# Routing before the attention units: gates first, one-hot matmuls for the slots, expert tiles ahead of the units, sums in the output

## The chip, the cores and the metric

The kernel runs on one core of one Trainium2 chip. The metric is the device time of one execution in microseconds (us), the median of several runs. The core has a matrix engine (PE), a vector engine (DVE), an activation engine (ACT), a general engine that also issues indirect transfers (POOL), and SP, which here only issues transfers. Each engine takes its instructions in the order written; semaphores join them.

## What is computed

The block takes x of 4 x 512 tokens with 256 channels, normalizes each token, and adds two branches to x: a differential attention and a mixture of experts.

```python
xn = _layernorm(x, axis=-1)
x = x + _L0_attn_ref(xn, ...) + _L0_ffn_ref(xn, ...)
# attention: 16 heads of 8 channels (two queries and keys each), values of 16
qkv = x @ Wqkv
lam = exp(dot(lambda_q1, lambda_k1)) - exp(dot(lambda_q2, lambda_k2)) + LAMBDA_INIT
A1 = _causal_sdpa(q1, k1, v); A2 = _causal_sdpa(q2, k2, v)
diff = A1 - lam * A2
diff = (1.0 - LAMBDA_INIT) * diff / sqrt(mean(diff * diff) + EPS)
return diff.transpose(0, 2, 1, 3).reshape(Bx, Tx, Cfull) @ Wproj
# experts: 8 of them, each token goes to its best two
gate_weights = softmax(x @ Wg + bg); topv, topi = top_k(gate_weights, 2)
h = gelu(x @ W1[e] + b1[e]); h = gelu(h @ W2[e] + b2[e])      # 256 -> 512 -> 512
out = sum over the two experts of topv * (h @ W3[e] + b3[e])   # 512 -> 256
```

## The kernel before

Attention is cut into 32 units (4 batches x 4 head groups x 2). A unit makes its scores twice on PE: "A" (line 1070) for the maxima that DVE takes (line 819), and "B" (line 1086), transposed, which ACT turns into exponentials (line 729); POOL masks the diagonal blocks (line 555), PE multiplies with the values ("V", line 1109) and turns the rows back ("o", line 1117). The queries and keys are split into three bf16 parts (part 0 on ACT, line 702; the rest and part 1 on DVE, lines 852 and 857; part 2 on POOL, line 521), stacked in DRAM (line 414) and loaded per unit into a ring of four (lines 383 and 385).

The experts work on 39 tiles of 128 slots; each tile belongs to one expert, a token takes one slot at each of its two experts, and the spare slots point to rows behind the 2048 tokens. A tile gathers its rows (POOL, line 578), is turned ("x", line 1140), goes through three layers (lines 1150, 1160, 1177; GELU on ACT, line 739), and its rows are added to the DRAM tensor `sums` by an indirect accumulating transfer (POOL, line 591). W1 and W2 of a tile's expert are loaded by SP two tiles and one tile ahead.

The order is written out by hand. In each unit slot PE follows the string `ORDER = "AB2B2ABmx2B2AB1AVA3o"`, in which the digits are the layers of one tile. `FIRST_TILE_UNIT = 4`: units 0 to 3 carry no tile, the 28 units 4 to 31 carry tiles 0 to 27, and the 11 tiles 28 to 38 run alone behind the units. Also behind the units stand the projection of the attention (line 1259) and its four accumulating transfers of 512 KB each (line 653), which alternate with the scatters of the tail tiles, each waiting for the one before. At the end `sums` is copied to `out` (line 467).

Ahead of the units stands a prologue. Per batch PE turns the normalized rows (line 1057; the rows themselves are made on DVE, line 802), makes the four groups of queries and keys (line 1192), and then the values and gates (line 1205). So the last gates come at the end of the prologue. The routing then runs on DVE (lines 899 to 939) between the maxima of units 0 and 1, and its result, which token and weight stands in which slot, is written to DRAM by 32 indirect scatters on POOL (line 547), in portions between the masks of units 0 to 2; it is read back in unit 3, where the first gathers start.

## Time and profile before

| what | value |
|---|---|
| three runs | 750.09 us median (749.69 to 751.78) |
| profiled execution | 750.98 us, of it 749.2 us span |
| busy in the span | PE 620.6, DVE 379.4, ACT 379.6, POOL 304.2 us |
| prologue to the first "B" of unit 0 | 99.2 us |
| units 0 to 3 (no tile) | 89.8 us |
| units 4 to 31 (a tile in each) | 419 us |
| eleven tail tiles, projection, adding | 132.4 us |
| copy of `sums` to `out` | 8.8 us |

The stages were cut where unit 0's and unit 4's first "B" start, where unit 31's rows are turned, and where the last transfer is issued. The profiled execution is 0.9 us above the median; its span leaves 1.8 us of it outside. A stage's limit has to be read from that stage: PE is 83% busy over the span, but 97% in the fourth row and about half in the third.

### The profile page before, as it was taken

The numbers are of one execution on the slowest core, as the hardware profiler recorded it, in microseconds if no ns is written. First come the engines' busy times: TensorE is split into PE (matmuls) and PEld (weight loads), VectorE is DVE, ScalarE is ACT, GpSimd is POOL, SyncE is SP. The second block draws the span as 40 slices with busy tenths as digits, with TensorE's granted clock in tenths as the row PEclk, the third lists the DMA queues.
The fourth block names the chain that finished last, engine by engine and source line by source line (L and its number), as shares of the span: only waits on it lengthen the run. The fifth ranks groups of instructions, "written<-read, shape, count | busy, mean of one in ns | idle before, by whom it ended". The sixth has DMA issues, their size and how long they took to land.

```text
span 749.2 us, 17322 instructions
## 1 busy us (share of the span) xinstructions
PE 620.6 (83%) x4894; PEld 435.0 (58%) x4895; DVE 379.4 (51%) x1538; ACT 379.6 (51%) x786; POOL 304.2 (41%) x441
## 2 busy tenths in 40 slices
PE   2991634666999999999999999999998888799592
PEld 1560211123676666666766676677666667698591
DVE  4752772553665666666656666666566114322000
ACT  2340230334677767767776677677756634222120
POOL 6341127573435444445354354353543442132221
PEclk9996855555999999999999999999999999899787
DMA  5444277502554564456445644554454436476654
GB/s 177 97 106 136 64 262 237 144 22 54 179 141 123 162 185 132 122 173 176 127 123 171 174 131 131 171 170 126 124 177 130 108 106 197 128 196 177 127 134 126
DMA packets 69517, 107.59 MB, mean 144 GB/s; under 512 B 9243, under 2 KB 31739, under 8 KB 69398
## 3 DMA queue, kind: packets, MB, share of 16 engines
q1 hardware_dynamic: 57430, 94.30, 40.3%
q0 software_dynamic: 10944, 12.49, 10.2%
q10 hardware_dynamic: 1104, 0.32, 0.2%
q8 instruction: 19, 0.31, 0.2%
q14 instruction: 20, 0.16, 0.1%
HBM read 90.82 MB, written 20.14 MB: 148 GB/s over the span
## 4 chain that ended last, share of the span: by engine, by line
PE 54%; DMA 14%; issue 10%; POOL 6%; ACT 6%; DVE 4%; SPq 3%; ACTq 1%; POOLq 1%; DVEq 0%
PE bank L1160 13%; PE bank L1109 8%; PE bank L1150 8%; PE bank L1177 6%; PE bank L1086 5%; PE bank L1070 5%; DMA xg<-xn_rows,idx 5%; ACT pt L729 4%; DMA sums<-ybuf,token_i 3%; DMA sums<-x_all 3%; PE bank L1192 3%; POOL slot_rows L547 2%; DVE masked_scores L819 2%; PE bank L1140 2%; SPq L383 2%
## 5 line engine op out<-in xcount | busy, mean ns | idle before, releaser
L819 DVE CUSTOM_DVE_ANT_0 masked_scores<-bank,mask_row 128x128 bf16<-128x128 f32 (+3 forms) x512 | 224.9, 486 | 113.7 <-PE bank L1070 109.5
L729 ACT ACTIVATE pt<-bank 128x512 f32<-128x512 f32 x320 | 173.7, 594 | 165.2 <-PE bank L1086 136.5
L1160 PE MATMUL bank<-hT,weights 128*128 128x128 f32 x1248 | 174.5, 289 | 0.0
L1160 PEld LDWEIGHTS bank<-hT,weights 128*128 128x128 f32 x1248 | 155.7, 199 | 21.0 <-issue 20.9
L555 POOL TENSOR_SCALAR_AFFINE_SELECT pt<-pt 128x512 f32<-128x512 f32 x128 | 80.0, 637 | 144.8 <-ACT pt L729 72.2
L739 ACT ACTIVATE hT<-bank,b12T 128x128 f32<-128x128 f32 x312 | 86.0, 380 | 79.9 <-PE bank L1160 73.9
L1109 PE MATMUL bank<-pt,v_unit 128*32 128x512 f32 (+3 forms) x1024 | 82.3, 461 | 13.6 <-issue 12.6
L1070 PE MATMUL bank<-k_ring,q_ring 48*128 48x128 bf16 (+3 forms) x512 | 66.9, 322 | 29.1 <-DVE mx L819 28.4
L1086 PE MATMUL bank<-q_ring,k_ring 51*128 51x384 bf16 (+3 forms) x512 | 66.4, 319 | 20.1 <-ACT pt L729 15.6
L1150 PE MATMUL bank<-xT,weights 128*128 128x128 f32 x624 | 80.7, 284 | 0.0
L1150 PEld LDWEIGHTS bank<-xT,weights 128*128 128x128 f32 x624 | 74.3, 195 | 6.3 <-issue 6.3
L1177 PE MATMUL bank<-weights,hT 128*128 x312 | 77.6, 392 | 0.0
L591 POOL DMA_INDIRECT sums<-ybuf,idx x28 | 45.1, 1609 | 75.2 <-DVE ybuf L972 73.5
L972 DVE TENSOR_SCALAR ybuf<-bank,slot_sb 128x256 f32<-128x256 f32 x39 | 18.8, 483 | 95.7 <-PE bank L1177 95.7
L1109 PEld LDWEIGHTS bank<-pt,v_unit 128*32 128x32 f32 x1024 | 29.0, 113 | 59.1 <-issue 55.2
L1177 PEld LDWEIGHTS bank<-weights,hT 128*128 128x128 f32 x312 | 57.1, 193 | 7.5
L1070 PEld LDWEIGHTS bank<-k_ring,q_ring 48*128 48x128 bf16 x512 | 18.3, 97 | 66.5 <-DVE mx L819 33.7
L947 DVE COPY outT<-bank 128x512 f32<-128x512 f32 x32 | 22.1, 692 | 61.0 <-PE bank L1109 61.0
L591 POOL DMA_INDIRECT sums<-ybuf,token_i x11 | 17.5, 1591 | 71.7 <-DVE ybuf L972 37.5
L1086 PEld LDWEIGHTS bank<-q_ring,k_ring 51*128 51x128 bf16 x512 | 21.3, 96 | 39.8 <-ACT pt L729 29.7
L729 ACT ACT_TABLE_LOAD x28 | 35.9, 1283 | 15.7 <-PE bank L1086 12.2
L819 DVE DVE_READ_ACCUMULATOR2_ANT mx<- 128x1 f32 x512 | 42.3, 83 | 0.0
(152 smaller groups left out, 609.2 us busy)
## 6 DMA issues: line engine op xcount, KB each, us to landing
weights<-in_L_ffn_W SPq DMA_DIRECT2D x39, 1024.0 KB
weights<-in_L_ffn_W SPq DMA_DIRECT2D x47, 512.0 KB
q_stack<-weights SPq DMA_DIRECT2D x16, 192.0 KB, 2.8
k_stack<-weights SPq DMA_DIRECT2D x16, 192.0 KB, 2.8
q_ring<-q_stack SPq DMA_DIRECT2D x64, 48.0 KB
k_ring<-k_stack SPq DMA_DIRECT2D x64, 48.0 KB
x_all<-in_L_attn_x SPq DMA_DIRECT2D x4, 512.0 KB, 8.6
q_ring<-q_stack SPq DMA_DIRECT2D x64, 32.0 KB
```

What stands on the lines that cost most here:

```text
L555: pool.affine_select(out=diag, in_=diag, compare_op=ALU.is_ge, fill=0.0, base=0, pattern=[[0, 4], [1, P]], channel_multiplier=-1).then_inc ...
L591: pool.indirect_dma_start(out=sums, out_offset=bass.IndirectOffsetOnAxis(ap=tokens, axis=0), in_=ybuf[:, q, :], in_offset=None, compute_op ...
L729: act.activation(pt[:, g, s, :], B_BANKS[s][:, :], ACT.Exp, scale=SCALE).then_inc(exp_done, 1)
L739: ins = act.activation(hT[layer][:, q, c, :], L_BANKS[layer][:, c * P:(c + 1) * P], ACT.Gelu, bias=b12T[:, bass.ds((layer * NE + e) * HC + ...
L819: ins = dve.tensor_tensor_reduce(out=masked_scores[:, s, at:at + w], in0=A_BANKS[s][:, at:at + w], in1=mask_row[:, T - w:T], scale=1.0, sc ...
L1070: mm = pe.matmul(A_BANKS[s][:, at:at + w], q_ring[rows, r, j, t * P:(t + 1) * P], k_ring[rows, r, j, 0:w], start=True, stop=True)
L1086: mm = pe.matmul(B_BANKS[s][:, at:at + w], k_ring[rows, r, j, kb * P:(kb + 1) * P], q_ring[rows, r, j, kb * P:T], start=True, stop=True)
L1109: mm = pe.matmul(T_BANK[32 * hh:32 * hh + 32, kb * P:T], v_unit[:, r // 2, kb, hh, :], pt[:, m, s, at:at + T - kb * P], start=(v == 0), st ...
L1150: mm = pe.matmul(L_BANKS[0][:, c * P:(c + 1) * P], w1_now[:, q, k * H + c * P:k * H + (c + 1) * P], xT[:, q, k, :], start=(k == 0), stop=( ...
L1160: mm = pe.matmul(L_BANKS[1][:, c * P:(c + 1) * P], w2_now[:, q, k * H + c * P:k * H + (c + 1) * P], hT[0][:, q, k, :], start=(k == 0), sto ...
L1177: mm = pe.matmul(y, hT[1][:, q, k, :], w3_sb[:, bass.ds((e * HC + k) * D, D)], start=False, stop=(k == HC - 1))
L1192: mm = pe.matmul(bank[2 + n % 2][:, :], wqk_heads[:, k, f, :], xnT[:, b % 2, k, :], start=(k == 0), stop=(k == KC - 1))
```

## The change

Five things change.

- Prologue: PE does turning and gates of all four batches first, then the 16 groups of queries and keys, in four banks instead of two. The routing steps on DVE stand between the steps of those groups. Part 1 goes from DVE to ACT, the normalized rows of batches 1 to 3 from DVE to POOL, and the ring loads of units 0 and 1 from SP to ACT's queue.
- Routing: instead of 32 scatters, DVE marks each entry's slot in one-hot tables (one comparison of 4096 columns, six operations of 1280 columns, all bf16, against counting patterns that POOL writes), and 32 matmuls of 128x240 add them up into the slots' tokens and weights.
- Tiles: `LEAD = 2`. Tiles 0 and 1 run ahead of unit 0, unit u carries tile u+2, and five tiles (34 to 38) are left behind the units.
- Sums: `sums` is `out` itself. SP starts it as a copy of x; the scatter has a bound of 2047 and leaves rows above it out, so spare slots need no rows behind. The closing copy is gone.
- Projection: batches 0 and 1 are turned and projected in units 30 and 31 in the place of the "A" scores that those no longer have, batches 2 and 3 in the tail; the four accumulating transfers stand at the end of unit 31, and ahead of the scatters of tiles 34, 35 and 38. Each is waited for at once, and so is each scatter of the tail.

W3 is loaded at the start and no longer in unit 1.

```diff
-    EARLY = [range(f * NG // 4, (f + 1) * NG // 4) for f in range(4)]
+
+    LEAD = 2
+    SLOTS_HI = NT + 1
...
-    slot_rows = scratch("slot_rows", [P * (NT + 1), 2], F32)
-    sums = scratch("sums", [N + P, D], F32)
+    sums = out.rearrange("b t d -> (b t) d")
     bias_rows = scratch("bias_rows", [3, NE, D], BF16)
...
+
+            for u in range(-LEAD, 0):
+                slot(-1, u % 4)
...
+
         def tile_of(i, r):
-            return 4 * i + (r - FIRST_TILE_UNIT)
-        TAIL_TILES = range(UNITS - FIRST_TILE_UNIT, NT)
+            return 4 * i + (r + LEAD)
+        TAIL_TILES = range(UNITS + LEAD, NT)
...
-                if b == 1:
-                    for k in range(4):
-                        sp.wait_ge(stacked[k], 16 * 2 * 2)
-                    sp.wait_ge(minus_in, 16 * 8)
-                    for u in range(3):
-                        load(0, u)
-            put_max(0, 0)
                 sp.wait_ge(stacked[k], 16 * 2 * B)
+            sp.wait_ge(rt, RT_STEPS)
+            load_w1(0, 0)
+            load_w2(0, 0)
+            load_w1(1, 1)
+            sp.dma_start(sums[0:N], x_rows).then_inc(sums_in, 16)
+            sp.wait_ge(bias_saved, 16)
+            sp.wait_ge(b3_cleared, 1)
+            sp.dma_start(b3_sb[0:3, :], bias_rows.rearrange("c e n -> c (e n)")).then_inc(b3_in, 16)
+            load(0, 2)
...
-                if in_head(i) and r == 0:
-                    sp.dma_start(sums[0:N], x_rows).then_inc(sums_in, 16)
-                    sp.dma_start(sums[N:], x_rows[0:P]).then_inc(sums_in, 16)
-                if in_head(i) and r == 1:
-                    sp.wait_ge(bias_saved, 16)
-                    sp.wait_ge(lg_ready, TT)
-                    sp.wait_ge(v_copied, TT)
-                    sp.wait_ge(xn_saved, 16 * 2)
...
+                load_w1(j + 2, r % 2, j + 1)
+                load_w2(j + 1, (r + 1) % 2, j + 1)
+                if not (before_units(i) or in_tail(i) and r > 0):
             unit_loop(sp, slot)
@@ -464,9 +481,7 @@
-            sp.dma_start(out.rearrange("b (p t) d -> (b p) (t d)", p=P // B),
-                         sums[0:N].rearrange("(p t) d -> p (t d)", p=P)).then_inc(out_saved, 16)
-            sp.wait_ge(out_saved, 16)
+            sp.wait_ge(sums_in, 16)
...
+            def norm_rows(t):
+                pool.tensor_scalar(xn_all[:, t, :], x_all[:, t, :], mv[:, t, 0:1], rstd[:, t:t + 1],
+                                   ALU.subtract, ALU.mult).then_inc(xn_ready[t // KB], 1)
+            pool.iota(iota_lo, pattern=[[1, P], [0, 2 * TT]], base=0, channel_multiplier=0,
+                      allow_small_or_imprecise_dtypes=True).then_inc(iotas, 1)
+            for b in range(1, B):
+                pool.wait_ge(scales_ready, b + 1)
+                for t in range(b * KB, (b + 1) * KB):
+                    norm_rows(t)
+            pool.iota(iota_hi, pattern=[[1, SLOTS_HI], [0, 2 * TT]], base=0, channel_multiplier=0,
+                      allow_small_or_imprecise_dtypes=True).then_inc(iotas, 1)
...
             def scatter_add(tokens, q):
                 pool.indirect_dma_start(out=sums, out_offset=bass.IndirectOffsetOnAxis(
                     ap=tokens, axis=0), in_=ybuf[:, q, :], in_offset=None,
-                    compute_op=ALU.add).then_inc(added, 16)
+                    compute_op=ALU.add, bounds_check=N - 1, oob_is_err=False).then_inc(added, 16)
...
+            def add_projected(b):
+                pool.wait_ge(proj_read, 2 * (b + 1))
+                pool.dma_start(sums[b * T:(b + 1) * T].rearrange("(t p) d -> p t d", p=P),
+                               proj_rows[:, b * KB:(b + 1) * KB, :], accum_op=ALU.add).then_inc(proj_added, 16)
+                pool.wait_ge(proj_added, 16 * (b + 1))
...
+            pool.wait_ge(tokens_ready, 1)
+            pool.wait_ge(xn_saved, 16 * (B + 1))
+            for j in range(3):
+                gather(j, j)
+            pool.wait_ge(sums_in, 16)
...
-                if not in_head(i):
-                    gather(tile_of(i, r) + 3, (r + 3) % 4)
...
                 if j + 3 < NT:
                     pool.wait_ge(xT_ps, j + 2)
                     gather_rows(token_i[:, j + 3:j + 4], (j + 3) % 2)
                 if j == TAIL_TILES[0]:
                     difference(LAST, 3)
-                if 0 <= b < B:
-                    pool.wait_ge(proj_read, KB * (b + 1))
-                    pool.dma_start(sums[b * T:(b + 1) * T].rearrange("(t p) d -> p t d", p=P),
-                                   proj_rows[:, b * KB:(b + 1) * KB, :], accum_op=ALU.add).then_inc(proj_added, 16)
-                    pool.wait_ge(proj_added, 16 * (b + 1))
+                    add_projected(1)
+                if j == TAIL_TILES[1]:
+                    add_projected(2)
+                if j == TAIL_TILES[4]:
+                    add_projected(3)
                 scatter_add(token_i[:, j:j + 1], j % 2)
+                pool.wait_ge(added, 16 * j + 16)
+                if j + 2 < NT:
+                    pool.sem_inc(rows_free, 1)
...
+            for n in range(4 * B):
+                part_0(n)
+                if n >= 1:
+                    part_1(n - 1)
...
+                if 8 <= n < 11:
+                    load_ring(act, 0, 0, (2 * (n - 8), 2 * (n - 8) + 1))
+                if 11 <= n < 14:
+                    load_ring(act, 0, 1, (2 * (n - 11), 2 * (n - 11) + 1))
...
+            def mark_slots():
+                do(dve.tensor_tensor(slot_onehot, iota_lo, lo_b[:, :].unsqueeze(1).to_broadcast([P, P, 2 * TT]),
+                                     ALU.is_equal))
...
+                do(dve.tensor_copy(block_b[:, :], block_f[:, :, :].rearrange("p c t -> p (c t)")))
+                do(dve.tensor_tensor(tile_values[:, 0], iota_hi, over_tiles(hi_b[:, :]), ALU.is_equal))
+                do(dve.tensor_scalar(tile_values[:, 1], tile_values[:, 0], row_no[:, 0:1], None, ALU.mult))
+                do(dve.tensor_tensor(tile_values[:, 2], tile_values[:, 0], over_tiles(block_b[:, :]), ALU.mult))
...
+            def mark_weights():
+                for k in range(3):
+                    ins = dve.tensor_tensor(tile_values[:, 3 + k], tile_values[:, 0],
+                                            over_tiles(wt_parts[:, k, :]), ALU.mult)
...
+                v = SLOT_BANK[:, 0:6 * SLOTS_HI].rearrange("p (v h) -> p v h", v=6)
...
+                do(dve.tensor_reduce(slot_sb[:, :, 1], v[:, 3:6].rearrange("p v h -> p h v"), X, ALU.add))
+                dve.tensor_copy(token_i[:, :], token_f[:, 1, :]).then_inc(tokens_ready, 1)
...
+
+            def queries_and_keys(n):
+                if n >= 4:
+                    pe.wait_ge(rest_ready, n - 3)
+                for k in range(KC):
+                    mm = pe.matmul(QK_BANKS[n % 4][:, :], wqk_heads[:, k, n % 4, :], xnT[:, n // 4, k, :],
+                                   start=(k == 0), stop=(k == KC - 1))
+                mm.then_inc(qk_ps, 1)
+
+            def slots():
+                pe.wait_ge(values_ready, 1)
+                for c in range(2 * TT):
+                    mm = pe.matmul(SLOT_BANK[:, 0:6 * SLOTS_HI],
+                                   slot_onehot[:, :, c], tile_values[:, :, :, c].rearrange("p v h -> p (v h)"),
+                                   start=(c == 0), stop=(c == 2 * TT - 1))
+                mm.then_inc(slots_ps, 1)
+            for b in range(B):
+                transposes(b)
+                values_and_gates(b)
+            pe.wait_ge(wqk_turned, 2 * KC)
+            for n in range(4 * B):
+                queries_and_keys(n)
+                if n == 4:
+                    pe.wait_ge(lg_ready, TT)
+                    ranks()
+                if n == 14:
+                    slots()
...
-                        scores(i + (r + 2) // 4, (r + 2) % 4, next(a))
+                    if what == "A":
+                        g = next(a)
+                        if not (in_tail(i) and r >= 2):
+                            scores(i + (r + 2) // 4, (r + 2) % 4, g)
+                        elif g == 0:
+                            turn_differences(r - 2)
+                        elif g == NG - 1:
+                            project(r - 2)
...
+                if j == TAIL_TILES[0]:
+                    turn_differences(2)
+                if j == TAIL_TILES[2]:
+                    turn_differences(3)
+                if j == TAIL_TILES[0]:
+                    project(2)
+                if j == TAIL_TILES[2]:
+                    project(3)
```

On PE, the start of the prologue. Before, line 1057 turns a batch, 1192 makes queries and keys, 1205 values and gates (the first batch and the start of the second are shown):

```order
L1057 MATMUL bank<-ident,xn_all 128x128 [waits xn_ready]
L1057 MATMUL bank<-ident,xn_all 128x128 x7
L1192 MATMUL bank<-weights 128x512 [waits xnT_ready,wqk_turned]
L1192 MATMUL bank<-weights 128x512 x3
L1192 MATMUL bank<-weights 128x512 [waits rest_ready]
L1192 MATMUL bank<-weights 128x512
L1192 MATMUL bank<-weights 128x512 [waits rest_ready]
L1192 MATMUL bank<-weights 128x512
L1057 MATMUL bank<-ident,xn_all 128x128 [waits xnT_ready,xn_ready]
L1057 MATMUL bank<-ident,xn_all 128x128 x7
L1205 MATMUL bank<-weights 128x264 x6
L1205 MATMUL bank<-weights 128x264 [waits lg_ready]
```

After, the end of the fourth batch's gates (line 1346; names of tiles are those of the memory that is reused), the first groups of queries and keys (line 1354) and the ranks (lines 1279, 1282) between them:

```order
L1346 MATMUL bank<-xg_words,pt 128x264 [waits lg_ready]
L1346 MATMUL bank<-xg_words,pt 128x264
L1370 MATMUL bank<-ident,b 128x64 [waits w_in]
L1354 MATMUL bank<-pt,hT_all 128x512 [waits wqk_turned]
L1354 MATMUL bank<-pt,hT_all 128x512 x7
L1354 MATMUL bank<-pt,hT_all 128x512 [waits rest_ready]
L1354 MATMUL bank<-pt,hT_all 128x512
L1279 MATMUL bank<-oh,below 128x128 [waits oh_ready,lg_ready]
L1282 MATMUL bank<-oh,onesb 128x120
L1282 MATMUL bank<-oh,onesb 128x112
```

The gates of all batches moved ahead of the first group of queries and keys, and the ranks stand behind the fifth.

On SP, the end of what is issued ahead of the units. Before, the first row of maxima, normalized rows, and the start of `sums`; the waits for the routing (`rt`) come after:

```order
L391 DMA q_ring<-mT 3x2x512 [waits mT_done]
L391 DMA q_ring<-mT 3x2x512
L425 DMA xn_rows<-xn_all 128x256 [waits xn_ready]
L426 DMA xn_rows<-xn_all 128x16x256
L428 DMA bias_rows<-weights 8x3x256 [waits bias_parts]
L434 DMA sums<-in_L_attn_x 32x16384 [waits stacked2,stacked3,stacked1,stacked0]
L435 DMA sums<-in_L_attn_x 16x2048
L383 DMA q_ring<-q_stack 24x1x1024
L385 DMA k_ring<-k_stack 24x1024
```

After, the waits behind the last stacks, and W1 and W2 of tile 0 and W1 of tile 1 (line 357 reads the tile's expert, lines 428 and 435 load):

```order
L357 TENSOR_LOAD texp [waits stacked3,stacked2,rt,stacked1,stacked0]
L357 ISA x2
L428 ISA
L428 DMA w_now<-in_L_ffn_W 128x2x512
L357 TENSOR_LOAD texp
L357 ISA x2
L435 ISA
L435 DMA w_now<-in_L_ffn_W 128x4x512
L357 TENSOR_LOAD texp
L357 ISA x2
L428 ISA
L428 DMA w_now<-in_L_ffn_W 128x2x512
```

The wait for `rt` now stands ahead of everything that SP issues for tiles 0 and 1; right behind these rows come the start of the sums and unit 2's ring loads, as the diff has them.

On POOL, the tail. Before, line 578 gathers a tile's rows, 591 scatters, 653 adds a batch's projection:

```order
L578 DMA xg<-xn_rows,token_i 128x256 [waits xT_ps]
L653 DMA sums<-x_all 128x4x256 [waits added,proj_read]
L591 DMA sums<-ybuf,token_i 2176x256 [waits y_ready,proj_added]
L578 DMA xg<-xn_rows,token_i 128x256 [waits xT_ps]
L653 DMA sums<-x_all 128x4x256 [waits added,proj_read]
L591 DMA sums<-ybuf,token_i 2176x256 [waits y_ready,proj_added]
L578 DMA xg<-xn_rows,token_i 128x256 [waits xT_ps]
L653 DMA sums<-x_all 128x4x256 [waits added,proj_read]
L591 DMA sums<-ybuf,token_i 2176x256 [waits y_ready,proj_added]
```

After, from the last scatter of the loop (lines 591, 604 and 610 in the same roles, 576 to 587 the last head difference):

```order
L604 DMA out<-ybuf,idx 2048x256 [waits y_ready]
L610 DMA out<-x_all 128x4x256 [waits added,proj_read]
L591 DMA xg_words<-xn_rows,token_i 128x256 [waits xT_ps,proj_added]
L576 TENSOR_TENSOR d_all<-a 128x4x64 [waits norm_done]
L581 TENSOR_TENSOR squares<-d_all 128x256 [waits diff_done]
L584 TENSOR_TENSOR squares<-squares 128x16x8 [waits pool_step]
L584 TENSOR_TENSOR squares<-squares 128x16x4 [waits pool_step]
L584 TENSOR_TENSOR squares<-squares 128x16x2 [waits pool_step]
L587 TENSOR_TENSOR ssq<-squares 128x4x4 [waits pool_step]
L610 DMA out<-x_all 128x4x256 [waits proj_read]
L604 DMA out<-ybuf,token_i 2048x256 [waits y_ready,proj_added]
L591 DMA xg_words<-xn_rows,token_i 128x256 [waits added,xT_ps]
```

The projected sums moved nearer to the units' end, and stand between fewer scatters.

## Rows read from the trace of the kernel before

**Rows 1.** Stages: start:end, length; busy us of each engine; clock, DMA share, GB/s.

```profile
0.00:16.70 16.70, 2.23 (x9) 1.78 (x11) 8.10 (x36) 4.14 (x11) 12.21 (x34) 1.00 0.64 198
16.70:99.20 82.50, 56.89 (x224) 30.93 (x226) 47.34 (x172) 21.14 (x44) 20.85 (x21) 0.85 0.40 105
99.20:189.00 89.80, 48.20 (x314) 17.53 (x308) 42.56 (x186) 27.24 (x50) 49.33 (x64) 0.56 0.47 142
189.00:608.00 419.00, 406.07 (x3630) 284.78 (x3626) 254.65 (x1081) 295.83 (x586) 186.41 (x292) 1.00 0.51 147
608.00:740.40 132.40, 107.18 (x725) 99.95 (x725) 26.80 (x66) 31.23 (x95) 35.39 (x30) 0.91 0.58 145
740.40:749.20 8.80, 0.00 (x0) 0.00 (x0) 0.00 (x0) 0.00 (x0) 0.00 (x0) 0.52 0.66 238
```

**Rows 2.** Timeline of PE: start, us; where unit 4 starts and unit 31 ends.

```profile
188.86 0.38 PE L1086 MATMUL bank<-q_ring,k_ring 51*128 51x512 bf16 x2
...
606.99 0.38 PE L1117 MATMUL bank<-ident,outT 128*128 128x128 f32 x2
```

**Rows 3.** Timeline of the prologue: normalized rows, a batch turned.

```profile
9.25 1.38 DVE L802 TENSOR_SCALAR xn_all<-x_all,mv,rstd 128x256 f32<-128x256 f32 x4
...
13.47 1.97 PE L1057 MATMUL bank<-ident,xn_all 128*128 128x128 f32 x8
```

**Rows 4.** Timeline: first and last of 36 ring loads, then one group's parts.

```profile
43.69 0.88 SPq L383 DMA_DIRECT2D q_ring<-q_stack  x1
...
64.71 0.30 SPq L385 DMA_DIRECT2D k_ring<-k_stack  x1
...
68.54 0.60 ACT L702 ACTIVATE weights<-bank 128x512 bf16<-128x512 f32 x1 [15.35 <-DMA q_stack<-weights]
...
69.17 0.69 DVE L852 TENSOR_TENSOR weights<-bank,weights 128x512 f32<-128x512 f32 x1 [15.71 <-ACT weights L702]
...
70.54 1.16 POOL L521 TENSOR_TENSOR weights<-weights 128x512 bf16<-128x512 f32 x1 [18.74 <-DVE weights L857]
```

**Rows 5.** Timeline: a routing step on DVE, the ranks on PE.

```profile
93.72 0.29 DVE L900 TENSOR_TENSOR eq<-logits,m 128x128 f32<-128x128 f32 x1
...
97.46 1.02 PE L1125 MATMUL bank<-oh,onesb 128*128 128x120 bf16 x15
```

**Rows 6.** Timeline: tile 0's rows are turned once its gather has landed.

```profile
174.96 0.66 PE L1140 MATMUL bank<-ident,xg 128*128 128x128 f32 x2 [4.20 <-DMA xg<-xn_rows,idx]
```

**Rows 7.** DMA issues: count, median us from issue to landing.

```profile
sums<-ybuf,idx POOLq DMA_INDIRECT x28, 4.2
...
out<-sums SPq DMA_DIRECT2D x1, 8.3
```

**Rows 8.** The chain that ended last, in the tail: start, us, what.

```profile
654.87 6.59 DMA sums<-ybuf,token_i
...
662.06 6.03 DMA sums<-x_all
...
676.30 12.45 DMA sums<-x_all
...
689.14 7.89 DMA sums<-ybuf,token_i
```

**Rows 9.** Timeline of POOL in the tail: first and last step of a head difference.

```profile
614.26 0.74 POOL L563 TENSOR_TENSOR d_all<-a 128x256 f32<-128x256 f32 x1
...
617.22 0.22 POOL L574 TENSOR_TENSOR ssq<-squares 128x16 f32<-128x16 f32 x1 [0.18 <-POOL squares L571]
```

**Rows 10.** Timeline of one unit in the loop: its masks, its first value matmuls.

```profile
314.61 2.40 POOL L555 TENSOR_SCALAR_AFFINE_SELECT pt<-pt 128x512 f32<-128x512 f32 x4 [4.34 <-ACT pt L729]
...
317.14 0.64 PE L1109 MATMUL bank<-pt,v_unit 128*32 128x512 f32 x4
```

**Rows 11.** Waits, 240 to 540 us: total us, times, longest.

```profile
POOL pt L555 <- DMA sums<-ybuf,idx: 55.0, 18, 3.9
```

More of the change, by code:

```diff
@@ L217, in build @@
         sd_ready = sem("sd_ready")
-        xn_ready = sem("xn_ready")
+        scales_ready = sem("scales_ready")
+        xn_ready = [sem(f"xn_ready{b}") for b in range(B)]
         xnT_ps = sem("xnT_ps")
@@ new lines, in part_1 @@
+            def part_1(n):
+                act.wait_ge(rest_ready, n + 1)
+                act.activation(parts[:, n % 4, 1, :], rest[:, n % 2, :], ACT.Copy).then_inc(part1, 1)
+            deviations(0)
+            copy_xnT(0)
+            act.wait_ge(v_cleared, 2)
+            for b in range(B):
+                if b + 1 < B:
+                    deviations(b + 1)
+                for k in range(KB):
+                    copy_v(b * KB + k)
+                    if k == 0 and b == 0:
+                        act.wait_ge(wqk_in, 16)
+                    if b == 0 and k < KC:
+                        for j in range(2):
+                            act.activation(wqk_heads[:, k, :, ROWS * j:ROWS * (j + 1)].rearrange(
+                                "p f (a d) -> p f a d", d=HD),
+                                wqk[:, k, :].rearrange("p (f a j d) -> p f a j d", f=4, j=2, d=HD)[:, :, :, j],
+                                ACT.Copy).then_inc(wqk_turned, 1)
+                if b + 1 < B:
+                    copy_xnT(b + 1)
@@ new lines, in slot @@
+            def slot(i, r):
+                if before_units(i):
+                    first_slots(i, r)
+                    return
+                j = tile_of(i, r)
+                a, bb, two = iter(range(NG)), iter(range(NG)), iter(range(HC))
+                for what in ORDER:
+                    if what == "A":
[6 more added lines that the diff above has]
+                            project(r - 2)
+                    if what == "B":
+                        scores_T(i, r, next(bb))
+                    if what == "m" and not (in_tail(i) and r == 3):
+                        turn_max(i + (r + 1) // 4, (r + 1) % 4)
+                    if what == "V":
+                        values(i, r)
+                    if what == "o":
+                        turn_rows(i, r)
+                    if what == "x":
+                        turn_x(j + 2, r % 2, turn_of(i, r, 2))
+                    if what == "1":
+                        layer1(j + 1, (r + 1) % 2, turn_of(i, r, 1))
+                    if what == "2":
+                        layer2(j, r % 2, next(two), turn_of(i, r, 0))
+                    if what == "3":
+                        layer3(j, r % 2)
```

797 lines of the change are left out of this document (418 added, 379 removed).

## The prediction

> **What bounds the kernel now.** I read the busy shares and the granted clock first, cut the span into stages where the slices change, and then read the chain of waits and the timelines at each cut. The stages have different limits [rows 1]. In units 4 to 31 PE is busy 406.07 of 419.00 us at full clock: 419/28 = 14.96 us a unit, and nothing but less PE work would shorten it. Units 0 to 3 take 89.80 us with PE busy 48.20 at a granted clock of 0.56 (near the lower of its two levels, 1.2 GHz): they carry no tile, and unit 4 can't start before the routing has come back, at 188.86 us [rows 2]. The eleven tiles of the tail take 132.40 us with PE at 107.18. Their chain runs through the scatters and the projected sums, one behind another, for the most part of its second half [rows 8]. The closing copy costs 8.80 us with no engine at work.
>
> So of 749.2 us some 189 go by before tiles ride in the loop, and 141 after. The change moves work between these two ends; the middle keeps its price per unit and gets longer.
>
> **The change part by part.** I sum when unit 0 starts, S; then 32 units; then the tail.
>
> *Gates.* The first batch is normalized at 9.25 + 1.38 = 10.6 us [rows 3]. A batch then needs its turning (1.97 us, [rows 3]), a copy by ACT of about the same size, the gates' matmuls, and beside that the next batch's rows, now on POOL: four of 256 columns at half of the 1.16 us that POOL takes for 512 columns [rows 4], 2.3 us. With the root, the scales and the handing over I estimate 6 us a batch, 18 for three, and 8 for the last one's turning, copy and gates: all gates at 37 us. Bounds: 32, if POOL's rows hide beside the gates; 45 if they and POOL's counting patterns queue up.
>
> *Queries, keys and routing.* Sixteen groups go through ACT (0.60), DVE (0.69), ACT again, POOL (1.16) and a stack that must land before a buffer comes free after four groups [rows 4]. POOL alone gives 16 x 1.16 = 18.6 us; the whole former prologue of 82.50 us [rows 1] for the sixteen and all gates gives 5 a group. Groups 0 to 8 have the small routing steps between them, some 25 of 0.29 us or less [rows 5]: I take 2.3 us a group, 20 us (14 to 30), to 58. In groups 8 to 13 ACT issues 24 ring loads. SP took 64.71 + 0.30 - 43.69 = 21.3 us for 36 of them, 0.59 each [rows 4]: 14.2 us, with twelve copies of 0.60 makes 21.4. Beside it DVE marks. By the two rows of DVE, 128 columns in 0.29 and 512 in 0.69, a column costs 1.04 ns: 4096 columns 4.4 us, six of 1280 columns 8.9, 13.3 in all, with six subtractions and small steps 19 to 20. ACT's issuing is the longer by a little: 58 + 21.4 = 79.
>
> The Trainium skill (VectorE: DVE Perf Modes, "The perf-mode tier table") says that a `tensor_tensor` on bf16 in SBUF runs at twice the rate of f32. No bf16 operation of that kind is in this trace; by the rule the marks would cost an estimated 7 instead of 13.3 us, and since ACT's issues last as long, the sum would stay within 2 us.
>
> Against the change speaks another of its sentences: GpSimd "Shares its SBUF interfaces with VectorE", with contention where VectorE has two SBUF inputs (GPSIMD Engine Reference, "8. Key points"). The marks have two, and POOL's part 2 runs beside them; by that rule an estimated 6 us would come on top. The rows show POOL's part 2 at 1.16 us with DVE idle [rows 4], and none beside such a mark.
>
> *Slots.* Thirty-two matmuls of 240 columns wait for the last mark. The fifteen rank matmuls, of 120 columns and fewer, took 1.02 us [rows 5], 0.07 each; with double the columns or more at a lower clock 0.07 to 0.44 each, 2.2 to 14 us; I take 5, as PE is hardly busy here. The last group with its parts and the steps that read the slots out: 5 more. The slots are known at 79 + 10 = 89 us (75 to 105). The 32 scatters and the read-back go away with units 0 to 3's waiting.
>
> *Tiles 0 and 1.* The gather takes a little over 4 us (PE waited 4.20 for it, [rows 6]): 94. Then two tiles that PE alone can't do in less than 2 x 107.18/11 = 19.5 us [rows 1]. SP decides more: behind the routing it issues 2 MB of W1 and W2 (8.4 us at the 238 GB/s of the closing copy, [rows 1]), the start of the sums (8.3 us, [rows 7]), twelve ring loads (7 us) and W1 and W2 of the next tiles (1.5 MB, 6 us): 89 + 30 = 119, and tile 1 ends some 7 later. S = 126. Bounds: 113 if PE is the limit (89 + 5 + 19.5), less with slots at 75; 142 with slots at 105. Before, unit 0 started at 99.2.
>
> *Units.* Each now carries a tile at the same order string: 32 x 14.96 = 478.7. The clock at the first ones and two shorter last units: 2 more (0 to 10). They end at 126 + 481 = 607. Before they ended at 607 too: the four units without tiles and their waits are paid for by what now stands ahead of unit 0. What is won must come from the tail.
>
> *Tail.* Five tiles are 5 x 9.7 = 49 us of PE, with two projections in it: not the bound. POOL's chain is: the scatter of tile 33, projection 0, the head difference (614.26 to 617.44, 3.2 us, [rows 9]), projections 1 and 2, five scatters, projection 3. Scatters landed in 4.2 us (median in the loop, [rows 7]) to 7.89, projections in 6.03 to 12.45 [rows 8]. I take 5.5 and 8.0, with 0.5 of issuing for each: 6 x 6.0 + 4 x 8.5 + 3.2 = 73, and 3 for the end. That is 76. Low ends: 6 x 4.7 + 4 x 6.5 + 3.2 = 57; high ends 6 x 8.4 + 4 x 13 + 3 = 105; neither end holds for all ten, so 64 to 90. Before it was 132.4 + 8.8 = 141.2. The copy that starts `out` is the same that started `sums`.
>
> *Bound on the scatter.* It drops rows instead of adding them to spare ones: 4.2 us from issue to landing before. No row shows a scatter with a bound; between 1 us less and twice as long I take no difference, since the transfer moves the same rows of 1 KB.
>
> Sum: 126 + 481 + 76 = 683 us of span, and the 1.8 us that lie outside it before (750.98 - 749.2): 684. The profiled execution lies 0.9 above the median, so 684 stands for the median as well.
>
> **The rivals.**
>
> *A longer start (0.14).* ACT's ring loads push part 0 and 1 back, the stacks of four buffers wait, and unit 2's ring and tile 1's weights come late behind the copy of x. For it: ACT waited 15.35 us for a stack before when SP had ring loads in front [rows 4]. Against: those were 36 in a row. S becomes 150, the time 684 + 24 = 708.
>
> *A shorter start and tail (0.12).* Groups at POOL's 1.2 us, marks cheap, tiles 0 and 1 at PE's rate: S = 110; scatters at 4.2: tail 65. 684 - 16 - 11 = 657.
>
> *The scatter with a bound is late: slower (0.05).* Masks of the next unit stand behind the scatter on POOL and wait for its landing: 18 times in 20 units, 55.0 us [rows 11]. The masks start at 314.61, the first takes a quarter of 2.40, and the values that need it come at 317.14 [rows 10]: 1.9 us of slack. A landing later by d costs 32 x (d - 1.9) in the loop and some 6 d in the tail. The gain of 66 is gone at d = 3.3 us, where the landing would be 7.5. At d = 4.2 (twice as long) it is 74 + 25 = 99 more: 783. Against it: the tail already shows landings of 7.89 beside other transfers, none over in the loop's median.
>
> *The routing gives nothing (0.04).* If the former four units weren't held by the scatters but by their own chains at the low clock, the tiles ahead of unit 0 run at half clock as well: two tiles 39 us, first units 25 instead of 15. S = 146, 10 more twice: 724.
>
> **How the numbers follow.** My forecast has 0.65, 684 us with 670 to 698 of its own. With the two rivals at 708 and 657 the range of 8 in 10 is 655 to 712. About 0.3% is what a measurement of this kernel tells from no change. Faster holds in all cases but the late scatter: 0.95; of its 0.05 I give 0.01 to a landing late by about 3.3 us, the same within that 0.3%, and 0.04 to slower.
>
> **What would show it.** Right: the first "B" of unit 0 at 113 to 142, ACT in a row of ring loads before it, units of 15.0 us, the last rows turned near 607, a tail chain of scatters and projections alone. Wrong: units over 15.3 us with masks waiting longer for the scatter; slots later than 105 us; PE on the tail's chain for more than a third; the start of `sums` in front of the weights of tile 1.

## The result: 3% faster, and 42 us short of the forecast

The changed kernel takes 726.49 us (median of ten runs, 722.45 to 730.62) against 748.11 us for the kernel before, measured beside it (744.48 to 751.78). The ratio is 0.971, with a 95% interval of 0.968 to 0.974. Forecast were 684 us, 655 to 712: the direction was right, the gain a third of what was forecast.

The profiled execution took 721.97 us with a span of 720.2 us, so 1.8 us lie outside the span, as before. It lies 4.5 us below the median; the forecast had taken it to lie 0.9 above. Cut at the same events, its stages answer to [rows 1]; the columns are the same.

```profile
0.00:142.40 142.40, 97.72 (x403) 59.17 (x406) 72.47 (x231) 42.18 (x93) 57.17 (x71) 0.83 0.59 179
142.40:189.00 46.60, 43.66 (x399) 30.52 (x395) 29.11 (x124) 30.78 (x63) 18.88 (x29) 1.00 0.55 166
189.00:608.00 419.00, 404.60 (x3593) 282.89 (x3593) 264.04 (x1123) 294.69 (x579) 182.12 (x282) 1.00 0.49 145
608.00:644.80 36.80, 31.92 (x216) 23.86 (x216) 8.33 (x18) 14.72 (x31) 10.80 (x18) 0.86 0.32 97
644.80:720.20 75.40, 49.03 (x323) 45.29 (x323) 16.25 (x36) 13.00 (x39) 19.85 (x18) 0.87 0.42 90
```

Unit 0 starts at 142.4 us (forecast 126), the loop ends at 644.8 (607), and the tail takes 75.4 (76). The third row is the loop as it was: 97% of PE at full clock. The fourth, the end of the loop, is not: PE has gaps and the clock is at 0.86. So the error of the profiled execution, 38 us, has two places, S with 16.4 us and the loop with 21.4; the rest of the 42 is its distance from the median.

The chain of waits ahead of unit 0 (start, us, what):

```profile
85.66 13.52 PE bank L1361 x32
99.17 3.43 PE bank L1354 x4
...
106.89 3.00 DMA k_stack<-d_all
...
111.09 4.14 DMA w_now<-in_L_ffn_W
...
115.37 3.76 PE bank L1307 x16
```

The slot matmuls (line 1361) take 13.5 us and not 5. Behind them come the last group (line 1354), its stack, and only then W1 of tile 0.

The timeline of PE at the end of the loop (start, us, form, idle time before and what ended it):

```profile
594.10 0.60 PE L1274 MATMUL bank<-ident,outT 128*128 128x128 f32 x4
597.92 1.94 PE L1389 MATMUL bank<-ident,d_all 128*128 128x128 f32 x8 [3.21 <-DVE d_all L385]
...
612.54 3.72 PE L1397 MATMUL bank<-wproj_sb,xn_all 128*128 128x256 f32 x16
...
617.93 0.60 PE L1274 MATMUL bank<-ident,outT 128*128 128x128 f32 x4
622.82 1.94 PE L1389 MATMUL bank<-ident,d_all 128*128 128x128 f32 x8 [4.28 <-DVE d_all L385]
...
644.20 0.60 PE L1274 MATMUL bank<-ident,outT 128*128 128x128 f32 x4
649.14 1.94 PE L1389 MATMUL bank<-ident,d_all 128*128 128x128 f32 x8 [4.35 <-DVE d_all L385]
```

Line 1274 ends a unit. From one to the next, units 30 and 31 take 23.83 and 26.27 us; the others behind unit 0 take 14.7 to 16.6. PE stands 3.21 us at the head of unit 30 and 4.28 at that of unit 31, where it turns the scaled differences (line 1389): it waits for the scaling (line 385), which DVE makes at the end of the unit before.

The rival of the late scatter is answered by the issues and waits (240 to 540 us for the wait, as in [rows 11]):

```profile
out<-ybuf,idx POOLq DMA_INDIRECT x34, 4.1
...
out<-x_all POOLq DMA_DIRECT2D x4, 512.0 KB, 6.3
```

```profile
POOL pt L568 <- DMA out<-ybuf,idx: 57.3, 19, 3.9
```

Landing takes 4.1 us against 4.2 [rows 7], the masks' wait 57.3 us against 55.0: these rows show no cost of the bound.

### The profile page after: what moved, and what is told of

Its sections match the earlier page's. It is cut to its first block, busy times and chain, and to the rows that moved or that the text cites. A ratio compares the mean times of both kernels' runs of the same rounds, so it can differ in the third digit from the quotient of the medians.

```text
span 720.2 us, 17408 instructions
## 1 busy us (share of the span) xinstructions
PE 626.9 (87%) x4926; PEld 441.7 (61%) x4927; DVE 390.2 (54%) x1529; ACT 395.4 (55%) x804; POOL 288.8 (40%) x418
## 4 chain that ended last, share of the span: by engine, by line
PE 64%; DMA 9%; issue 8%; ACT 8%; DVE 6%; POOL 3%; ACTq 0%; SPq 0%; POOLq 0%; DVEq 0%
PE bank L1317 16%; PE bank L1307 9%; PE bank L1266 9%; PE bank L1334 6%; PE bank L1243 6%; PE bank L1229 6%; ACT pt L757 4%; DMA xg_words<-xn_rows,idx 3%; ACT L757 3%; PE bank L1346 2%; DMA out<-x_all 2%; PE bank L1297 2%; PE bank L1361 2%; PE bank L1397 1%; PE bank L1253 1%
## 5 line engine op out<-in xcount | busy, mean ns | idle before, releaser
L1317 PE MATMUL bank<-hT_all,w_now 128*128 128x128 f32 x1248 | 179.2, 291 | 2.6 <-ACT hT_all L771 2.1
L1317 PEld LDWEIGHTS bank<-hT_all,w_now 128*128 128x128 f32 x1248 | 157.1, 199 | 28.7 <-issue 28.6
L771 ACT ACTIVATE hT_all<-bank,b12T 128x128 f32<-128x128 f32 x312 | 85.6, 382 | 63.0 <-PE bank L1317 56.0
L604 POOL DMA_INDIRECT out<-ybuf,idx x34 | 54.3, 1596 | 106.6 <-DVE ybuf L1076 105.9
L1307 PE MATMUL bank<-xT,w_now 128*128 128x128 f32 x624 | 81.1, 284 | 0.3 <-DMA w_now<-in_L_ffn_W 0.3
L1307 PEld LDWEIGHTS bank<-xT,w_now 128*128 128x128 f32 x624 | 74.3, 195 | 7.5 <-issue 6.7
L1334 PE MATMUL bank<-w_sb,hT_all 128*128 x312 | 76.3, 387 | 0.0
L1266 PE MATMUL bank<-pt,v_unit 128*32 128x512 f32 (+3 forms) x1024 | 75.5, 436 | 0.0
L1334 PEld LDWEIGHTS bank<-w_sb,hT_all 128*128 128x128 f32 x312 | 56.2, 190 | 7.8
L771 ACT ACT_TABLE_LOAD x34 | 43.6, 1283 | 19.0 <-PE bank L1307 14.6
L591 POOL DMA_INDIRECT xg_words<-xn_rows,idx x37 | 37.9, 1024 | 29.5 <-POOL idx L598 29.5
L1229 PEld LDWEIGHTS bank<-k_ring,q_ring 48*128 48x128 bf16 x512 | 17.1, 94 | 36.3 <-issue 18.6
```

The costliest lines, as they stand in the source:

```text
L591: pool.indirect_dma_start(out=xg[:, q, :], out_offset=None, in_=xn_rows, in_offset=bass.IndirectOffsetOnAxis(ap=tokens, axis=0)).then_inc( ...
L604: pool.indirect_dma_start(out=sums, out_offset=bass.IndirectOffsetOnAxis(ap=tokens, axis=0), in_=ybuf[:, q, :], in_offset=None, compute_op ...
L771: ins = act.activation(hT[layer][:, q, c, :], L_BANKS[layer][:, c * P:(c + 1) * P], ACT.Gelu, bias=b12T[:, bass.ds((layer * NE + e) * HC + ...
L1229: mm = pe.matmul(A_BANKS[s][:, at:at + w], q_ring[rows, r, j, t * P:(t + 1) * P], k_ring[rows, r, j, 0:w], start=True, stop=True)
L1266: mm = pe.matmul(T_BANK[32 * hh:32 * hh + 32, kb * P:T], v_unit[:, r // 2, kb, hh, :], pt[:, m, s, at:at + T - kb * P], start=(v == 0), st ...
L1307: mm = pe.matmul(L_BANKS[0][:, c * P:(c + 1) * P], w1_now[:, q, k * H + c * P:k * H + (c + 1) * P], xT[:, q, k, :], start=(k == 0), stop=( ...
```

## The experiments

My theory after these traces: the projection in units 30 and 31 stalls PE and costs some 20 us; the slot matmuls run at half clock after PE's wait and cost 8; POOL's rows hold up the gates. Ratios are to the kernel before in the same group of runs. The changed kernel itself, run again as a base:

> The changed kernel once more, as the base of this group of runs. Expected: 722 to 731 us, with unit 0's first 'B' at 142 us, units 30 and 31 at 24 and 26 us, and a tail of 75 us.

Measured: 724.01 us, ratio 0.967 (0.960 to 0.975). Unit 0 starts at 141.6 us here. In the five executions that have the changed kernel's prologue untouched (this one, the first, and three of the runs below) it starts at 141.3 to 143.4; a difference of the start has to be read against that.

**Turning later.**

```diff
-                        elif g == 0:
+                        elif g == 2:
                             turn_differences(r - 2)
```

> In units 30 and 31 the turning of the head differences stands in the place of the third 'A' instead of the first, and nothing else changes. Theory (stall): PE stands 4.3 us at the head of each of the two units for norms that DVE makes only at the end of the unit before, and the clock falls behind it; with the turning later both go, the units fall from 23.8 and 26.3 us to about 18.5 each (14.96 without 2.1 of 'A', with 5.7 of turning and projecting), and the time falls by some 13 us. Rival (work): the turning, the projection and DVE's copies are themselves what makes these units long; then the idle stretch only moves to another place in the unit and the time falls by 3 us or less.

Measured: 713.83 us, ratio 0.952 (0.945 to 0.960), 10 us less.

```profile
599.51 0.60 PE L1274 MATMUL bank<-ident,outT 128*128 128x128 f32 x4
607.73 1.04 PE L1389 MATMUL bank<-ident,d_all 128*128 128x128 f32 x8
...
618.69 0.60 PE L1274 MATMUL bank<-ident,outT 128*128 128x128 f32 x4
626.59 1.04 PE L1389 MATMUL bank<-ident,d_all 128*128 128x128 f32 x8
637.55 0.60 PE L1274 MATMUL bank<-ident,outT 128*128 128x128 f32 x4
```

The turning waits for nothing and takes 1.04 us instead of 1.94, and the units take 19.2 and 18.9 us. So of the 50.1 us of the two units 12 were the stall and what followed from it. The time fell by 10 only: unit 29 took 19.4 us in this execution, with a granted clock of 0.82, against 16.6 in the first, with 1.00. The remaining 38 are 8.5 more than the 14.9 and 14.6 us that these two units took in the kernel before: the work itself.

**Projection in the tail.**

```diff
-                        elif g == 0:
-                            turn_differences(r - 2)
-                        elif g == NG - 1:
-                            project(r - 2)
...
+                b = j - TAIL_TILES[0]
+                if b < B:
+                    turn_differences(b)
...
-                    add_projected(1)
...
+                else:
+                    add_projected(j - TAIL_TILES[1])
```

> All four batches are turned and projected in the tail (tiles 34 to 37), and their adding transfers stand ahead of the scatters of tiles 35 to 38; units 30 and 31 carry no projection. Theory: units 30 and 31 fall to 13 to 15 us each, 22 less; the tail has 11 us more of PE work but waits for POOL's chain anyway, which keeps its scatters and adding transfers and has one adding transfer more behind the units: 75 becomes 80 to 84. Together 13 to 17 us less. Rival (adding decides): the four adding transfers now all end late, behind the last tiles; the tail grows by as much as the units lose, and the time stays within 3 us.

DVE's copies for the two batches go along (not shown).

Measured: 699.26 us, ratio 0.933 (0.926 to 0.940), 25 us less. Units 30 and 31 end like plain ones, 14.9 and 14.6 us:

```profile
595.89 0.60 PE L1262 MATMUL bank<-ident,outT 128*128 128x128 f32 x4
610.80 0.60 PE L1262 MATMUL bank<-ident,outT 128*128 128x128 f32 x4
625.40 0.60 PE L1262 MATMUL bank<-ident,outT 128*128 128x128 f32 x4
```

And its tail, from the end of these rows to 698.0, takes 72.0 us, less than the 75.4 with two projections fewer in it. Its chain shows why (transfers of the chain that ended last):

```profile
640.53 4.83 DMA out<-ybuf,token_i
647.14 6.46 DMA out<-x_all
...
655.33 7.43 DMA out<-ybuf,token_i
663.35 6.25 DMA out<-x_all
...
670.39 2.80 DMA out<-ybuf,token_i
673.76 6.47 DMA out<-x_all
```

Behind 640 us scatters and adding transfers alternate, as the forecast had it, and PE's work lies beside them; it is busy 52.8 us in this tail against 49.0 in the changed kernel's, at a granted clock of 0.92 against 0.87. In units 30 and 31 the projection cost nearly its full time on PE and a stall; here, where PE waits anyway, no cost of it shows.

**Square roots a unit later**, on top of that version:

```diff
-                if in_tail(i) and r == 0:
+                if in_tail(i) and r == 1:
                     roots(0, slice(0, B - 1))
```

The norms on DVE go one unit later with them (not shown).

> As in the run with the projection in the tail, and the square roots of batches 0 to 2 stand on ACT at the end of unit 29 instead of unit 28, their norms on DVE one unit later. Theory: ACT waits 2.3 us at the end of unit 28 for the means of the last difference, with two table loads around it, and unit 29 is 19.4 us long for that; a unit later the means are there long before, unit 29 falls to 15 to 16, unit 30 rises by 1 to 2 for the table loads, and the time falls by 2 to 3 us (699 to 697). Rival: the two table loads make the 4 us, not the wait; unit 30 takes over what unit 29 loses, and the time stays within 1 us.

Measured: 699.64 us, ratio 0.934 (0.928 to 0.940). Unit 29 falls from 19.45 to 15.92 us and unit 30 stays at 14.92, so the wait made the difference and not the table loads. Most of it came by way of the clock: the granted clock of unit 29 is 1.00 here and was 0.82 there, and in the changed kernel, with the same wait of 2.14 us at its head and the clock at 1.00, unit 29 took 16.63. The span of the profiled execution is 2.5 us shorter (695.5), 1.6 of them ahead of unit 0, and the medians don't tell the two apart.

**Rows on DVE again.**

```diff
-                for t in range(b * KB, (b + 1) * KB):
-                    norm_rows(t)
...
+                    if k >= 1 and b + 2 < B:
+                        norm_rows((b + 2) * KB + k - 1)
```

> The normalized rows of batches 1 to 3 are made on DVE again, as in the kernel before, instead of POOL. Theory: POOL's four rows of a batch take 4.84 us where DVE takes 1.38, and each batch's turning waits for them; the three batches win some 2 us each, the first group of queries and keys starts at 39 instead of 45 us, and the time falls by 5 to 7 us. Rival: the scales and the roots of ACT set the pace of a batch, not the rows; the gates end within 2 us of where they did, and the time with them.

Measured: 723.43 us, ratio 0.967 (0.960 to 0.974): no difference to the base. The gates end at 42.6 instead of 45.2 us. The rival is nearer, though the gates moved by 2.6 us and not by 2 or less: DVE then waits 1.28 to 1.39 us per batch for ACT's root, and for its copies.

**Keeping PE busy ahead of the slot matmuls.** The added matmuls' result is read by nothing.

```diff
                 if n == 14:
+                    pe.wait_ge(b12T_ready, 1)
+                    for _ in range(20):
+                        pe.matmul(B12_BANK[:, :], wqk_heads[:, 0, 0, :], xnT[:, 0, 0, :], start=True, stop=True)
                     slots()
```

> Twenty matmuls of 128x512 whose result nobody reads stand ahead of the 32 slot matmuls, so that PE works instead of waiting 9 us for the marks; nothing else changes. Theory (clock): the slot matmuls took 13.5 us because the clock had fallen to 0.50 in PE's wait; at full clock they take 6 to 7, and the whole is 6 us shorter than the changed kernel (724 to 718). Rival (access): each reads its weights and its columns with a stride of 32 elements and takes 0.42 us for that at any clock; they stay at 12 us or more, and the time stays within 2 us.

Measured: 733.06 us, ratio 0.977 (0.969 to 0.985), 9 us above the base by the medians, since the twenty took 17.3 us, twice what I had reckoned; unit 0 starts at 153.7 us. The slot matmuls took 13.49 us all the same: 8 of them in their first 3 us, with the granted clock at 1.00, and 8 in 3 us at 0.50. The clock theory falls.

**The sets of matmuls.** Three sets, unread, stand ahead of the slot matmuls and behind the same twenty:

```diff
+                        pe.matmul(B12_BANK[:, 0:V], flat_1[:, c * P:(c + 1) * P], flat_v[:, c * V:(c + 1) * V], start=True, stop=True)
...
+                        pe.matmul(B12_BANK[:, 0:V], slot_onehot[:, :, c], flat_v[:, c * V:(c + 1) * V], start=True, stop=True)
...
+                        pe.matmul(B12_BANK[:, 0:V], flat_1[:, c * P:(c + 1) * P],
+                                  tile_values[:, :, :, c].rearrange("p v h -> p (v h)"), start=True, stop=True)
```

> After twenty such matmuls and the wait for the marks, three more sets of 32 matmuls of 128x240 write a bank that nobody reads, ahead of the slot matmuls: first with weights and columns side by side in memory, then with the weights a stride of 32 elements apart, then with the columns so. One look at the time of each set at the same clock. Clock theory: 0.1 to 0.15 us each in all sets at full clock, and the slot matmuls behind them 0.2 at most. Access theory: the set with the columns apart, or that with the weights apart, takes twice or more of the first set's time, 0.2 to 0.4 us each, and the slot matmuls take as long as the slowest. The kernel's time is 10 to 25 us above the changed one and tells nothing.

The one execution took 756.13 us, 32 above the base and more than expected. PE's timeline, the three sets (lines 1386, 1388, 1390) and the slot matmuls behind them; then four stretches of the third set (length, PE's busy time and count, granted clock):

```profile
93.71 3.44 PE L1386 MATMUL bank<-xn_all,x_all 128*128 128x240 bf16 x32
96.99 3.44 PE L1388 MATMUL bank<-xn_all,x_all 128*128 128x240 bf16 x32
100.27 13.07 PE L1390 MATMUL bank<-xn_all,x_all 128*128 128x240 bf16 x32
113.17 13.50 PE L1361 MATMUL bank<-xn_all,x_all 128*128 128x240 bf16 x32
```

```profile
100.30:103.30 3.00, 3.00 (x8) 1.00 0.00 0
103.30:106.30 3.00, 3.00 (x8) 0.94 0.00 0
106.30:109.30 3.00, 3.00 (x9) 0.50 0.00 0
109.30:112.30 3.00, 3.00 (x9) 0.50 0.00 0
```

With all side by side a matmul takes 0.107 us, with the weights apart the same, with the columns 32 elements apart 0.41. Of the third set 8 matmuls begin in 3 us at full clock and 9 at half: the access is the price, and the clock falls under it with PE busy all the time. The Trainium skill (SBUF — State Buffer, "Door 1: The DMA port swizzle (why `[64,N]` ≈ `[32,N]`)") says that full bandwidth needs consecutive accesses to the same 16-byte line; these columns lie 64 bytes apart, and the rows agree for them; the weights, as far apart, cost nothing that the second set shows.

**Columns side by side.**

```diff
-            "p (v h c) -> p v h c", v=6, c=2 * TT)
+            "p (c v h) -> p c v h", v=6, c=2 * TT)
...
-                return v.unsqueeze(1).to_broadcast([P, SLOTS_HI, 2 * TT])
+                return v.unsqueeze(2).to_broadcast([P, 2 * TT, SLOTS_HI])
```

POOL's counting pattern and DVE's marks are written in the same order (not shown).

> The table that the slot matmuls stream is laid out with the 240 columns of one matmul side by side (before 32 elements apart), and POOL's counting pattern with it; nothing else changes. Theory (access): 32 x 0.107 us as in the look at the sets, 3.4 instead of 13.5 us; the tokens come 10 us earlier, unit 0's first 'B' at 132 instead of 142, the whole at 714 instead of 724. Rival: the marks on DVE, which now write in steps of 240 columns and spread one value over 40, lose what the matmuls win (8 us more on DVE), and the time stays within 3 us.

Measured: 718.06 us, ratio 0.964 (0.956 to 0.971); unit 0 starts at 135.8 us.

```profile
89.01 5.14 PE L1361 MATMUL bank<-xn_all,x_all 128*128 128x240 bf16 x32 [12.36 <-DVE xn_all L991]
```

The matmuls fall to 5.1 us (0.16 each, at a granted clock of 0.67 behind PE's wait), but DVE's marks end 3.4 us later: both held in part. Some 6 us of the start are won in the trace; the interval of the ratio overlaps the base's, so the times alone don't show it.

**The last group ahead of the slots.**

```diff
-                if n == 14:
+                if n == 15:
                     slots()
```

> The last group of queries and keys stands ahead of the slot matmuls instead of behind them. Theory: the stacks of the last group, for which SP's loads of W1 and W2 wait, and POOL's last part 2, for which the first gather waits, then run beside the slot matmuls; W1 of tile 0, landed at 115.2 us before, lands ahead of the gathered rows, and tile 0 starts 4 us earlier (unit 0 at 138 instead of 142), the whole 4 us shorter. Rival: the tokens come just as late, 3.5 us later than the slots did, so tile 0 starts within 1 us of where it did and nothing is won.

Measured: 722.33 us, ratio 0.963 (0.956 to 0.969). Unit 0 starts at 139.4 instead of 141.3 to 143.4. The trace shows 2 to 4 us, the medians can't tell them.

**Part 2 on DVE.**

```diff
-                    pool.tensor_tensor(parts[:, n % 4, 2, :], rest[:, n % 2, :], parts[:, n % 4, 1, :],
...
+                dve.tensor_tensor(parts[:, n % 4, 2, :], rest[:, n % 2, :], parts[:, n % 4, 1, :],
```

> Part 2 of all sixteen groups goes from POOL to DVE. Theory (shared access): DVE's small steps that took 0.9 to 1.2 us instead of 0.17 to 0.3 did so because POOL's part 2 ran at the same time; with POOL idle there all of them take 0.3 us or less and the marks 0.8 to 0.9 us each, 6 us less on DVE, against 16 x 0.45 = 7 us of part 2 on it. The start of the slot matmuls stays within 2 us of 85.5, the time within 2 us. Rival (no contention): the long steps stay, DVE has 7 us more, and the slot matmuls start at 92.

Measured: 724.21 us, ratio 0.971 (0.965 to 0.976), as the theory had it: what the steps win, part 2 takes, with 0.68 us a group on DVE and not the 0.45 reckoned with. The slot matmuls start at 86.1 us. In the changed kernel, POOL's part 2 and beside it two choice steps, then the first and last marks:

```profile
50.18 1.16 POOL L545 TENSOR_TENSOR d_all<-d_all 128x512 bf16<-128x512 f32 x1 [8.26 <-ACT d_all L709]
50.22 0.27 DVE L907 TENSOR_REDUCE wm<-eq 128x16 f32<-128x128 f32 x1
50.53 0.96 DVE L908 TENSOR_TENSOR oh<-eq,wm 128x128 f32<-128x128 f32 x1
...
70.86 2.98 DVE L978 TENSOR_TENSOR x_all<-w_now,lo_b 128x4096 bf16<-128x4096 bf16 x1
...
82.36 3.24 DVE L991 TENSOR_TENSOR xn_all<-xn_all,wt_parts 128x1280 bf16<-128x1280 bf16 x3
```

The step of line 908 (line 903 there) and the marks with POOL idle:

```profile
51.41 0.29 DVE L903 TENSOR_TENSOR oh<-eq,wm 128x128 f32<-128x128 f32 x1
...
73.20 2.29 DVE L973 TENSOR_TENSOR x_all<-w_now,lo_b 128x4096 bf16<-128x4096 bf16 x1
...
83.74 2.29 DVE L986 TENSOR_TENSOR xn_all<-xn_all,wt_parts 128x1280 bf16<-128x1280 bf16 x3
```

The step of line 907, which has one operand, is not held up. In the changed kernel's trace eight small steps with two operands, neither of them a bank, begin beside a part 2 and end 0.02 to 0.16 us behind it, line 908's among them. It goes the other way too: a part 2 that began during the first mark took 2.06 us instead of 1.16.

**All that helped.** The edits of the projection, the roots, the rows, the columns and the last group.

> All that helped together: projection in the tail, square roots a unit later, normalized rows on DVE, the last group of queries and keys ahead of the slot matmuls, and their columns side by side. Theory: the gains lie in different stretches and add up: 724 - 25 (projection) - 2 (roots) - 2 (rows) - 3 (order) - 10 (columns) = 682. Rival: with tokens earlier, SP's loads of W1 and W2, the copy of x and the stacks decide when tiles 0 and 1 run; of the 15 us at the start half is lost, 690.

Measured: 686.99 us, ratio 0.921 (0.915 to 0.928), 37 us under the changed kernel's base by the medians, which stand in different groups of runs, and 4.6% of the kernel before, some 34 us, by the ratios; unit 0 starts at 130.5, the loop ends at 611.2, the tail takes 73.5. It beats both kernels, and its loop of 480.7 us is the 481 of the forecast. The start won 11.9 us of the 15 hoped for: W1 of tile 0 lands at 102.3, behind the last stacks, which now wait for DVE's longer marks, so the rival holds in part.

## Why the prediction was wrong, by its steps

- *Units: "two shorter last units: 2 more".* This step failed most, by 21.4 us (502.4 against 481), and it took the time out of the range: with the loop as forecast the sum would be some 700. I read the lines on the "A" scores' place, saw work of PE going into a place that had become free, and reckoned only with what falls away. The place was worth nothing: without "A" and without the projection the two units take 14.9 and 14.6 us, in the kernel before and with the projection in the tail, against 14.8 for most others, while PE waits for ACT. The turning and the projection come on top, with 4.8 us of PE a unit at full clock (1.04 and 3.72). And the place of the first "A" is the unit's head, behind which everything queues, while DVE's scaling stands at the end of the unit before. The run with the projection in the tail shows the whole of it, 25 us of time and a loop of 483 us; the run with the later turning splits the two units' excess into 12 of stall and 8 of work. The square roots' wait on ACT in unit 29 cost another 0.7 us in the first execution, and 3.5 in the run with the projection in the tail, where the clock fell behind it.
- *Slots: "I take 5".* They took 13.5 us, at the high end of the bound of 2.2 to 14. The rank matmuls stream columns that lie side by side, the slot matmuls columns 32 elements apart, and that is a price of its own: 0.41 against 0.107 us. The last group and the reading out took 7 and not 5. So the slots were known at 106.1 us against 89, later than the 105 that stood among the signs of being wrong.
- *Gates: 37 us.* 45.2, just over the upper bound. POOL took 1.21 us for a row of 256 columns with two scalars (4.86 for four), and not half of the 1.16 of its subtraction over 512. But with the rows on DVE they still end at 42.6. The rest is put down to the waits for ACT's root and copies that this trace shows; that is argued, as no run here changed them.
- *Groups 0 to 8, then 9 to 13.* 24 us against 20, and 16 against 21.4. DVE bounds the second stretch, busy 15.05 of 15.6 us, and not ACT's issues, so the rival of a longer start by ACT's ring loads fell too. The marks cost 9.3 us and not 13.3, but small steps were held up by POOL.
- *Shared access.* The sentence of the Trainium skill that spoke against the change (GPSIMD Engine Reference, "8. Key points") is borne out: steps of 0.29 us take 0.96 beside POOL's part 2, and seven of line 940 take 3.15 us, 1.32 with POOL idle. The 6 us that I estimated for the marks by it were too much: they take 9.3 us beside POOL and 6.8 with POOL idle. The Trainium skill's table of rates (VectorE: DVE Perf Modes, "The perf-mode tier table") holds as well: 4096 bf16 columns in 2.29 us with POOL idle, 0.56 ns each against 1.04 in f32, and the marks' 6.8 us are near the 7 estimated by it.
- *Tiles 0 and 1: 37 us.* 36.3, but by luck. I had SP's transfers decide. Only the stacks and W1 of tile 0 do, up to 115.4 us; from there on the chain is PE's work with some ACT between, 27 us for the two tiles and not 19.5, at first at a low clock. The start of the sums and the ring loads are not on the chain. The two stretches, with the columns of [rows 1]:

```profile
111.00:125.00 14.00, 9.41 (x45) 7.17 (x46) 5.37 (x20) 2.42 (x5) 1.50 (x3) 0.62 0.92 328
125.00:142.40 17.40, 16.93 (x127) 14.21 (x127) 8.56 (x39) 6.26 (x18) 4.01 (x5) 0.95 0.79 227
```

- *Tail: 76 us.* 75.4, and this too is in part luck. The chain was to be scatters and projected sums alone. In the changed kernel PE stands on it for 20.8 us, from 681.4 to 702.1, with projection 3 and the last tiles, 28% of the tail; fewer transfers are on it, and one takes 9.5 us. It has the forecast form only in the run with the projection in the tail. Its lines, as in [rows 8]:

```profile
661.99 9.53 DMA out<-x_all
...
672.32 5.42 DMA out<-ybuf,token_i
...
682.05 5.79 PE bank L1317 x32
...
694.92 3.57 PE bank L1317 x32
```

- *The scatter's bound, the time outside.* Nothing and 1.8. These steps were right.
- *The rival at 724, "the routing gives nothing".* The number is near the measured one, the mechanism is not: it had the first units at 25 us and half clock, and they take 13.8 to 15.9 with the clock at 1.00.

The prediction's terms add up to 684.8, and to 683.9 less the 0.9 for the median. With S at 142.4 and the loop at 502.4 the sum gives 142.4 + 502.4 + 75.4 + 1.8 = 722.0, the profiled execution. The statement that what is won must come from the tail was right, and of the 66 us won there the two places above gave back 38.

## What to carry to other kernels

Work that is moved into a stage costs what the engine that bounds that stage takes for it, and a wait at the head of its order: move it to where that engine waits. Before a one-hot matmul is priced by the nearest matmul, look at how far apart its columns lie. Where steps of two engines are laid beside each other to hide them, check that they don't share what they read through.

## What the runs showed of the hardware

- Matmuls with columns 64 bytes apart took 3.8 times as long (0.41 against 0.107 us), with weights as far apart no longer, and the granted clock fell from 1.00 to 0.50 under them with PE busy 3.00 of 3.00 us, without a loss of rate (8 began in 3 us at 1.00, 9 at 0.50).
- A DVE step of 0.29 us beside a POOL subtraction of 1.16 us ended at 51.49, 0.15 us after it (50.18 to 51.34). The Trainium skill (SBUF — State Buffer, "SBUF: two separate sides") calls the pair of ports an exclusive lock held for the whole instruction; these rows agree, and so do the seven other steps, which end 0.02 to 0.16 us behind a part 2.
